# A fused attention and ternary feed-forward layer: the attention's output is read back transposed by the DMA

**Profiler page.** One profiled execution on the slowest core, in us unless ns is written; L12 is line 12 of the kernel. 1 busy time (PEld: TensorE's weight loads), 2 busy tenths in 40 slices (PEclk: granted clock), 3 DMA queues, 4 the chain that ended last, 5 costly groups with the idle time before them and its releaser, 6 DMA issues.

```text
span 2165.8 us, 57479 instructions; the slowest of 8 cores (2158.1 to 2165.8 us)
## 1 busy us (share of the span) xinstructions
PE 2092.6 (97%) x21826; PEld 1314.9 (61%) x21826; DVE 1225.2 (57%) x2229; ACT 1332.8 (62%) x1372; POOL 373.7 (17%) x638
## 2 busy tenths in 40 slices
PE   6999999999999989999999999999999999998998
PEld 3566655556565556756667576675765656656665
DVE  3466767777887445645455354554554535545654
ACT  1588888888887855575665656657556575563111
POOL 4323223333333210010100101101011010110110
PEclk9999999999999999999999999999999999999999
DMA  9347574444545633413233132231321403213221
GB/s 155 72 153 196 161 192 152 137 126 150 148 133 136 186 102 89 133 60 106 68 96 106 36 101 92 78 101 49 100 86 59 120 24 99 88 56 120 85 67 44
DMA packets 114075, 230.65 MB, mean 106 GB/s; under 512 B 42768, under 2 KB 61584, under 8 KB 113296
## 3 DMA queue, kind: packets, MB, share of 16 engines
q1 hardware_dynamic: 106992, 210.21, 30.8%
q0 software_dynamic: 6816, 16.78, 4.9%
HBM read 203.87 MB, written 39.86 MB: 113 GB/s over the span
## 4 chain that ended last, share of the span: by engine, by line
PE 86%; ACT 4%; DVE 4%; DMA 3%; issue 3%; POOL 0%; DVEq 0%; SPq 0%; ACTq 0%; POOLq 0%
PE mm L914 19%; PE mm L890 19%; PE sc L809 13%; PE pv L833 11%; PE mm L735 10%; PE mm L748 5%; PE mm L863 5%; ACT pb L1237 3%; DMA wup<-wup_s 1%; ACT L1237 1%; PE mm L876 1%; PE mm L849 1%; PE mm L777 1%; PE mm L763 1%; DMA xT<-xt 1%
## 5 line engine op out<-in xcount | busy, mean ns | idle before, releaser
L1237 ACT ACTIVATE pb<-sc,bias 128x1024 bf16<-128x1024 f32 (+1 forms) x1088 | 1144.1, 1086 | 373.4 <-PE sc L809 359.3
L914 PE MATMUL mm<-wdn,hT 128*128 128x512 fp8e4 x2048 | 482.7, 380 | 0.0
L890 PE MATMUL mm<-xnT,wup 128*128 128x256 bf16 x4096 | 457.9, 274 | 10.1 <-DMA wup<-wup_s 8.4
L890 PEld LDWEIGHTS mm<-xnT,wup 128*128 128x128 fp8e4 x4096 | 399.6, 98 | 61.6 <-issue 13.9
L833 PEld LDWEIGHTS pv<-vs,pb 128*128 128x128 bf16 x8428 | 346.7, 98 | 117.9 <-issue 9.1
L833 PE MATMUL pv<-vs,pb 128*128 128x65 bf16 x8428 | 382.7, 194 | 4.5 <-DVE ast L1049 3.6
L1248 ACT ACTIVATE hT<-mm 128x512 bf16<-128x512 f32 x256 | 152.8, 597 | 357.9 <-PE mm L890 357.8
L914 PEld LDWEIGHTS mm<-wdn,hT 128*128 128x128 bf16 x2048 | 184.8, 98 | 249.5 <-issue 61.6
L735 PE MATMUL mm<-xT,wq 128*128 128x512 bf16 x1024 | 297.3, 387 | 18.4 <-DMA xT<-xt 13.6
L809 PE MATMUL sc<-qt,kt 64*128 64x512 bf16 (+3 forms) x1152 | 209.0, 368 | 4.1 <-ACT pb L1237 3.7
L1179 DVE TENSOR_TENSOR hsq<-hT 128x512 f32<-128x512 bf16 x240 | 166.0, 692 | 74.4 <-ACT hT L1248 72.0
(11 more groups left out here) (79 smaller groups left out, 1388.9 us busy)
## 6 DMA issues: line engine op xcount, KB each, us to landing
wup<-wup_s SPq DMA_DIRECT2D x128, 512.0 KB, 4.1
wr<-w_up SPq DMA_DIRECT2D x64, 512.0 KB, 4.1
wr<-w_down SPq DMA_DIRECT2D x64, 512.0 KB, 4.1
yb<-x SPq DMA_DIRECT2D x32, 512.0 KB, 3.9
out<-yb SPq DMA_DIRECT2D x32, 512.0 KB, 2.8
xT<-xt POOLq DMA_DIRECT2D x16, 512.0 KB, 34.2
att_s<-ast SPq DMA_DIRECT2D x64, 128.0 KB, 3.3
atto<-att_s SPq DMA_DIRECT2D x8, 1024.0 KB, 5.7
```

The source lines that it names most:

```text
L890: ins = e.matmul(mm[k][:, 256 * b:256 * b + 256], wup8[:, (2 * g + b) % 16, ch, :], xnT[:, ch, :], start=(ch == 0), stop=(ch == 7))
L914: ins = e.matmul(mm[k][:], hT[:, fb, 128 * (i % 2):128 * (i % 2) + 128], wdn8[:, fb, 512 * h:512 * h + 512], start=(fb == 0), stop=(fb == ...
L1237: e.activation(pb[:, u % NPB, :, off:512], sc[u % 2][:, :, off:512], AF.Exp, bias=bias[:, col:col + 1], scale=0.125).then_inc(exp_done, 1)
```

**Starting point.**

- time, median of 3: 2166.76 us (2166.12 to 2168.65)
- the profiled execution's own time: 2167.55 us
- its span, slowest core: 2165.8 us (all cores 2158.1 to 2165.8)
- TensorE (PE) matmul busy: 2092.6 us, 97%
- VectorE (DVE) / ScalarE (ACT) / GpSimd (POOL) busy: 1225.2 / 1332.8 / 373.7 us
- granted TensorE clock, mean of core 0: 0.994
- chain that ended last, by engine: PE 86%, ACT 4%, DVE 4%, DMA 3%, issue 3%
- of the chain, by line: mm L914 19%, mm L890 19%, mm L863 5%, mm L849 1%

**Computes.**

```
# x: (8, 4096, 1024) float32, one layer
qkv  = (x @ w_qkv).reshape(B, L, 3, 16, 64)
att  = softmax(causal(q @ k^T / 8)) @ v          # 16 heads
x    = layernorm(x + att.reshape(B, L, 1024) @ w_out)
# ternary feed-forward: weights become -1, 0, +1 against 0.5 * mean|w|
h    = gelu(ternary(w_up)   applied to x / rms(x))     # 1024 -> 4096
y    = ternary(w_down)      applied to h / rms(h)      # 4096 -> 1024
out  = layernorm(x + y)
```

**Modification.** The plain load of a block into atto, the 8 x 4 groups of TensorE transposes and VectorE's copies go. In their place SyncE issues eight DMAs with transpose for each block, one for each head pair: 512 rows x 128 columns of att_s go to 128 partitions x 512 elements of aT. The load of the next block is planned after the output projection of the block's last tile, and waits for it; block 0's waits for the last v product of the first half. The output projection waits for all eight DMAs of its block. atto is gone, the parking buffers kpk and vpk have memory of their own in the first half, and the plan's estimate of the time in a stage leaves out the transposes.

```diff
-        def att_trans(c):
-            def tile(tt):
-                take("trans", c, tt)
-                put("trans", c, tt)
-                if tt == 3:
-                    next_att[1] += 1
-                    load_att()
-                put("trans_out", c, tt)
-                give("trans", c, tt)
-                yield 8 * MM128
-            return [tile(tt) for tt in range(4)]
...
         def proj(i):
...
+            if i % 4 == 3:
+                next_att[1] += 1
+                load_att()
             put("ln1", i)
...
-            32 * MM512 + 16 * MM128 + (s % 2 == 0) * 32 * MM128
+            32 * MM512 + 16 * MM128
             + (s > 2) * (60 + 128 * MM512) for s in range(2, 16)]
...
-                gens.append(woven(down(2 * prev), 3, sums(prev), *trans))
-            else:
-                gens += trans
+                gens.append(woven(down(2 * prev), 3, sums(prev)))
...
-    park = ExitStack()
-    kpk = sb(park, "kpk", [128, 2, 512], BF16)
-    vpk = sb(park, "vpk", [128, 2, 4, 130], BF16)
-    park.close()
-    atto = sb(ctx, "atto", [128, 4, D], BF16)
...
+    kpk = sb(one, "kpk", [128, 2, 512], BF16)
+    vpk = sb(one, "vpk", [128, 2, 4, 130], BF16)
     one.close()
...
                 elif kind == "proj":
...
-                        ka, na = fill["trans", i // 4, i % 4]
-                        w.wait_ge(emptied[ka], na)
+                        w.wait_ge(att_in, 16 * NP * (i // 4 + 1))
...
                     if c > 0:
-                        k, n = fill["trans", c - 1, 3]
-                        w.wait_ge(filled[k], n)
+                        k, n = fill["proj", 4 * c - 1, 1]
                     else:
-                        for a in (6, 7):
-                            w.wait_ge(*turn(kpk_out, a))
-                            w.wait_ge(*turn(vpk_out, a))
-                        w.wait_ge(sq_done, n_sq["k", PARKED, 7])
-                    e.dma_start(
-                        atto[:],
-                        att_h[512 * c:512 * c + 512]
-                        .rearrange("(s q) d -> q s d", q=128)
-                    ).then_inc(att_in, 16)
+                        k, n = fill["v", W_ORDER[-1], NCH - 1]
+                    w.wait_ge(filled[k], n)
+                    for p in range(NP):
+                        e.dma_start(
+                            aT[:, p],
+                            att_h[512 * c:512 * c + 512,
+                                  128 * p:128 * p + 128],
+                            transpose=True).then_inc(att_in, 16)
```

More of the change, by code:

```diff
@@ L465, in build @@
             prev = s - 3
-            trans = []
-            if s % 2 == 0 and 0 <= half < 16:
-                trans = att_trans(half // 2)
             if 0 <= prev < 16:
-                gens.append(woven(down(2 * prev), 3, sums(prev), *trans))
-            else:
-                gens += trans
+                gens.append(woven(down(2 * prev), 3, sums(prev)))
             if 0 <= half < 16:
@@ L842, in _ @@
                     atts += 1
[L843 to L852, removed]
                 elif kind == "proj":
@@ L1099, in _ @@
                     ).then_inc(ter_done, 1)
-                elif kind == "trans_out":
-                    c, tt = row[1:]
-                    k, n = fill["trans", c, tt]
-                    w.wait_ge(filled[k], n)
[L1104 to L1113, removed]
                 elif kind == "proj_out":
@@ L1445, in _ @@
                     if c > 0:
-                        k, n = fill["trans", c - 1, 3]
-                        w.wait_ge(filled[k], n)
-                    else:
-                        for a in (6, 7):
-                            w.wait_ge(*turn(kpk_out, a))
-                            w.wait_ge(*turn(vpk_out, a))
-                        w.wait_ge(sq_done, n_sq["k", PARKED, 7])
-                    e.dma_start(
-                        atto[:],
-                        att_h[512 * c:512 * c + 512]
-                        .rearrange("(s q) d -> q s d", q=128)
-                    ).then_inc(att_in, 16)
+                        k, n = fill["proj", 4 * c - 1, 1]
+                    else:
+                        k, n = fill["v", W_ORDER[-1], NCH - 1]
[6 more added lines that the diff above has]
+                            transpose=True).then_inc(att_in, 16)
                 elif kind == "load_xr":
```

**Forecast.** The prediction took TensorE to bound the kernel where the change acts. Its terms, -14.1 - 1 + 6 + 3 = -6 us, gave 2160.7 us, stated as 2160 us, range 2146 to 2184.

**Outcome.** The kernel now needs 0.54% more time.

The kernel became slower: 2180.49 us against 2168.44 us before, a ratio of 1.0054 (95% interval 1.0034 to 1.0074). The profiled execution took 2176.72 us, 9.2 us more than that of before. Some executions of every kernel fall into a slower state, so the ratios compare fast executions alone, with the kernel before measured beside each, while the times given are medians over all (that of block 7's load moved alone, 2166.87 us, is the highest of its six fast executions, the lowest being 2163.29).

A forecast was written before the change was run, and what follows sets the result against it.

The forecast's parts named there:

- The saving: Feed-forward stages: 32 groups of transposes leave TensorE at 0.44 us each, 14.1 us, plus 1 us for VectorE's dropped copies.
- The loads of blocks 1 to 6: Loads between the first and last block: most of a stage to land, so nothing was counted for them.
- Block 0: First output projection: slips about 6 us, as transposing loads wait for the last v product and q stores wait behind.
- 8 us from 777.2: Block 0: all eight transposing pieces, partly overlapped, estimated at 8 us after the last v product, about 777.2.
- Block 7: SyncE ahead of already late weight loads: eight issues in place of one, and slower packets, add some 3 us.
- The other side that was named: Pieces at half the estimated rate or less, one after another: 26 us before block 0's projection, block 7's weights held, near 2185 us.

**Why the prediction was wrong.**

It said 2160 us, 6 us faster; the kernel took 2180.49 us against 2168.44, a ratio of 1.0054. The main cause: at two of the eight blocks the load holds up SyncE's queue, and work that is needed at once stands behind it. It is held twice over, by what the load has to wait for (at block 0 the last v product, 24 us later than the old load was issued) and by the issues themselves: SyncE needs about 1.26 us for one transposing load, 10.3 us for the eight of block 0 and 10.7 us for those of block 7, in place of 0.37 us for one plain load. With aT in memory of its own and block 7's load moved behind the weight loads, the same transposing loads took 2148.71 us, 0.9914 times the time before (0.9885 to 0.9943). With order and memory as in the change but eight plain copies, which leave out the transposition and hold SyncE for 4.2 us at block 0, the time was 2168.66 us, a ratio of 0.9995 (0.9971 to 1.0018): so of the 32 us between 2180.49 and 2148.71 about 12 go with the length of the issues, and the rest with the order and the shared memory.

1. **The saving, forecast as 15.1 us (32 groups of transposes at 0.44 us, and 1 us for the copies): right.** On core 0 the stretch of blocks 1 to 6 (from GpSimd's row factors of the first stage of the second half to those of the 13th) was 12.25 us faster in the changed kernel, and the last two stages 1.66 us. The forecast's 0.44 us for 24 groups would be 10.6 us in the first of these; the rest is not taken apart, since the change also spreads the attention otherwise over the stages. With 1.8 us (4 x 0.44, an estimate) for block 0's tiles, which lie inside a stretch that lost time, that is 15.7 us. In the kernel with both losses removed the same three parts were 13.4 us faster than before (2.06 us to the first stage, which holds block 0, 11.08, and 0.25 at the end). The loads of blocks 1 to 6, forecast to cost nothing, have a stage or more to land, and TensorE never waits for one of them.

2. **Block 0, forecast as a slip of 6 us: the step that failed, mis-sized threefold.** The mechanism was named rightly: the load must wait for the last v product because aT shares memory with the first half, and the q store that VectorE needs stands behind it in SyncE's order. Its cost was 17.7 us (15.95 us by which the first stage of the second half was late, and the 1.8 us saved inside it); with aT in memory of its own that stage was 18.0 us earlier than in the changed kernel. The 6 us do not follow from the forecast's own terms: 8 us from 777.2 end at 785.2, 1.3 us after the old start of the projection, 783.91, and nothing is set down for the chain behind the store. (The row at 777.23 is VectorE's copy of v, which follows the product; in the changed kernel the product was full by 774.58.) Three things were too small or missing. The issues were taken to overlap, 8 us until all has landed, by the landing time of plain stores; but SyncE is held for each, 10.32 us in all, so the q store went out at 785.01, 34 us later than before. The path then does not end with the data: the store has to land, VectorE, which waited 19.47 us, evicts q and v and masks the attention weights, and TensorE's projection starts at 795.20, some 8 us after the block had landed. (With the load moved behind the q stores and issued from 775.12 us, 0.5 us later than in the changed kernel, the projection started with the data at 787.22, and the kernel took 2173.89 us.) And in the windows of 780 to 800 and 800 to 820 us, the end of a standstill of 15 us and what follows, TensorE was granted a mean clock of 0.53 and 0.72, 0.97 and 0.77 before; a projection 11 us late became a stage 16 us late, to which this clock fits, though no run separates its share.

3. **Block 7, forecast as 3 us: mis-sized too, 6.3 us.** The wait for up-projection weights behind the load grew from 5.0 to 10.5 us on core 0; the clock fell to 0.74 from 1980 to 2000 us, 0.83 before. The forecast counted the issues and slower packets. The eight issues took 10.7 us; with plain copies, whose issues took 5.3 us, the wait was 6.6 us. What it did not see is that the 5.0 us of before come from the same place: SyncE stands before the load until the attention's last store has landed. The first weight load went out 5.5 us behind that store before and 14.5 us in the changed kernel; with this load alone moved behind four weight loads it went out 0.5 us behind it, the wait was gone (0.4 us), and the kernel took 2166.87 us, a ratio of 0.9982 to the kernel before (0.9969 to 0.9994).

4. **The other side that was named, 8 x 3.3 us one after another and 2185 us, was near the outcome for another reason.** A transposing load lands 2.9 us after its issue (median), not at half the rate of the 3.3 us taken from plain stores; it is the issues that go one after another, at 1.26 us each. That 2180 us lies near the 2185 us is luck.

The sum on core 0: -15.7 + 17.7 + 6.3 = +8.3 us, which is what its span grew by (the estimated 1.8 us stands in it once on each side). The profiled executions differ by 9.2 us and the medians by 12 us; what makes the other 3 us is not settled. The wait for weights differs between the cores of one execution (10.5 to 13.3 us), which may be part of it.

**What to carry to other kernels.**

Price a DMA twice: until it lands, and for how long its issue holds the engine that issues it; look then at what stands behind it in that engine's order, and who needs it how soon. A change that replaces one issue by many belongs where the queue has slack: with the same eight loads per block the kernel was 20 us faster or 12 us slower than before, by where two of the blocks' loads stood in the order and whose memory aT shared (about 7 of the 20 us are a wait at block 7 that the kernel before had too). When a buffer gets new contents by a new way, ask which older buffers share its memory: here the sharing moved a load by 24 us, and everything behind it in the queue with it.

**What the runs showed of the hardware.**

All loads of aT on core 0, in the changed kernel and then with plain copies in their place: duration of the issue, min/median/max in ns, and time from issue to landing.

```profile
L1408 SPq DMA_TRANSPOSE aT<-att_s x64: 1122/1262/2233, 774.6 to 1986.5; - x64
DMA to landing us min/median/max: 2.5/2.9/5.4
```

```profile
L1408 SPq DMA_DIRECT2D aT<-att_s x64: 370/507/2362, 772.8 to 1972.7; - x64
DMA to landing us min/median/max: 2.3/3.5/5.3
```

A transposing load of 512 x 128 bf16 elements held SyncE for 1262 ns (median); with a plain copy of the same bytes in 256-byte pieces it was 507 ns, and the old plain load of a whole block took 370 ns. The eight of a block held it for 10.3 to 12.1 us in the changed kernel; what makes the issue so long is not shown. The landing of one load was no slower in this kernel: 2.9 us from issue for a transposing load, 3.5 us for a plain copy, though the plain copies follow one another faster; with aT in its own memory the median of the transposing loads was 4.0 us. A whole block takes longer for all that: 12.1 us from the first transposing issue until TensorE could start on the data (with block 0's load behind the q stores), 5.7 us to landing for the old plain load. The Trainium skill says in Advanced Engine Details and Errata, X-Bar Transpose (TRN2), that transposing DMAs are as fast as regular ones. By the landing of one load the trace agrees (2.9 us against 3.5 us); by the time that the issuing engine is held it does not (1262 ns against 507 ns), and that difference goes with about 12 us of this kernel's time (2180.49 us, and 2168.66 us with the plain copies).
